# Four graph layers on one core: the broadcast attention terms kept tile by tile and head by head

**Trace summary.** One profiled execution on the slowest core, in us unless ns is written; L12 is line 12 of the kernel. 1 busy time (PEld: TensorE's weight loads), 2 busy tenths in 40 slices (PEclk: granted clock), 3 DMA queues, 4 the chain that ended last, 5 costly groups with the idle time before them and its releaser, 6 DMA issues.

```text
span 1291.8 us, 26291 instructions
## 1 busy us (share of the span) xinstructions
PE 1243.9 (96%) x8278; PEld 1026.0 (79%) x8278; DVE 982.3 (76%) x3896; ACT 1018.5 (79%) x2785; POOL 921.7 (71%) x1870
## 2 busy tenths in 40 slices
PE   6899999999999999999999999999999999999987
PEld 5677888787888888888888888888888887787775
DVE  2477787877877788888777878777888877787774
ACT  2588888887888888888888888888888888878842
POOL 4576777777787777778777877877877678676631
PEclk8999999999999999999999999999999999999999
DMA  6001111101111101111110011110011120000000
GB/s 207 2 26 34 34 42 34 30 21 42 42 42 42 34 18 33 42 42 42 42 42 20 23 42 42 42 42 26 10 33 42 33 67 20 23 26 18 18 33 25
DMA packets 43579, 47.84 MB, mean 37 GB/s; under 512 B 11184, under 2 KB 38960, under 8 KB 43440
## 3 DMA queue, kind: packets, MB, share of 16 engines
q1 hardware_dynamic: 41856, 44.44, 11.8%
q10 hardware_dynamic: 1584, 1.71, 0.5%
HBM read 37.62 MB, written 8.52 MB: 36 GB/s over the span
## 4 chain that ended last, share of the span: by engine, by line
PE 66%; ACT 11%; DVE 10%; POOL 9%; issue 2%; SPq 1%; DMA 1%; DVEq 0%; POOLq 0%
PE ps L545 11%; PE ps L557 9%; PE ps L607 8%; PE ps L564 7%; PE ps L649 7%; PE ps L661 5%; PE ps L670 4%; PE ps L620 4%; ACT z L773 4%; PE ps L585 3%; DVE z L843 3%; PE ps L636 3%; POOL val L496 2%; PE ps L599 2%; ACT z L697 2%; POOL z L474 2%
## 5 line engine op out<-in xcount | busy, mean ns | idle before, releaser
L474 POOL TENSOR_SCALAR z<-z,rec 128x256 f32<-128x256 f32 x768 | 362.5, 492 | 142.6 <-DVE rec L920 127.7
L773 ACT ACTIVATE z<-z,neg_max 128x256 f32<-128x256 f32 x512 | 253.9, 501 | 31.1 <-DVE neg_max L909 30.8
L545 PE MATMUL ps<-ident,z 128*128 128x128 f32 x1792 | 237.5, 274 | 8.8 <-POOL z L519 5.4
L545 PEld LDWEIGHTS ps<-ident,z 128*128 128x128 f32 x1792 | 204.2, 141 | 34.6 <-issue 10.0
L909 DVE CUSTOM_DVE_ANT_0 z<-ps,mask_n 128x256 f32<-128x256 f32 x512 | 185.3, 418 | 41.7 <-PE ps L620 37.3
L697 ACT ACTIVATE z<-z,cols 128x256 f32<-128x256 f32 x320 | 137.8, 499 | 23.4 <-DVE neg_max L850 23.2
L843 DVE CUSTOM_DVE_ANT_0 z<-pT,mask_t 128x256 f32<-128x256 f32 x256 | 147.9, 635 | 1.4 <-DMA pT<-passing 1.4
L761 ACT ACTIVATE pT<-ps 128x1024 f32<-128x1024 f32 x128 | 129.7, 1017 | 23.0 <-PE ps L636 12.1
L519 POOL TENSOR_SCALAR z<-z,neg_max 128x256 f32<-128x256 f32 x128 | 65.4, 521 | 89.8 <-ACT z L697 89.6
L564 PE MATMUL ps<-val,pT 128*128 128x259 f32 x512 | 124.8, 388 | 3.2 <-ACT pT L790 2.9
L767 ACT ACTIVATE z<-z,neg_max 128x256 f32<-128x256 f32 x256 | 126.7, 500 | 0.3
(11 more groups left out here) (87 smaller groups left out, 2606.4 us busy)
## 6 DMA issues: line engine op xcount, KB each, us to landing
pT<-passing SPq DMA_DIRECT2D x32, 512.0 KB, 4.4
x_in<-in_x SPq DMA_DIRECT2D x32, 256.0 KB, 5.1
qkT<-in_adj SPq DMA_DIRECT2D x32, 256.0 KB, 2.7
out<-x_run SPq DMA_DIRECT2D x32, 256.0 KB, 4.0
w_sb<-in_L_gnn_W SPq DMA_DIRECT2D x3, 256.0 KB, 8.0
w_sb<-in_L_gnn_W SPq DMA_DIRECT2D x1, 512.0 KB, 7.7
passing<-cols SPq DMA_DIRECT2D x32, 4.0 KB, 2.0
pT<-in_L_gnn_a ACTq DMA_DIRECT2D x2, 128.0 KB, 4.9
```

What stands on the lines that cost most here:

```text
L474: made = op.tensor_scalar(z[s][:, h % 4, t, :], z[s][:, h % 4, t, :], factor(h, t), 0.0, ALU.mult, ALU.add)
L545: done = tr(halves(b)[:, m, t * P:(t + 1) * P], z[s][:, h % 4, t, m * P:(m + 1) * P], ident[:])
L773: made = fn(z[s][:, h % 4, t, :], z[s][:, h % 4, t, :], ACT.Exp, scale=-1.0, bias=neg_max1[s][:, h, t:t + 1], accum_out=sum1[s][:, h, t:t ...
```

**Starting point.**

| | before |
|---|---|
| median of 3 runs | 1290.32 us (1289.22 to 1290.39) |
| the profiled execution: its own time, its span | 1293.55 us, 1291.8 us |
| PE busy | 1243.9 us, 96% |
| DVE busy | 982.3 us, 76%, 3896 instructions |
| ACT busy | 1018.5 us, 79% |
| POOL busy | 921.7 us, 71% |
| chain that ended last, by engine | PE 66%, ACT 11%, DVE 10%, POOL 9%, issue 2%, SPq 1%, DMA 1% |
| DMA packets | 43579, of them 11184 under 512 B |
| passing<-cols, 32 issues of 4.0 KB | 2.0 us to landing |
| pT<-passing, 32 issues of 512.0 KB | 4.4 us to landing |

**Task.**

```python
def _L2_gnn_ref(adj, x, W1, att_src1, att_dst1, b1, W2, att_src2, att_dst2, b2):
    def gat_layer(x, mask, W, a_src, a_dst, bias, concat):
        B, N, _ = x.shape
        H, F = a_src.shape
        xl = (x @ W).reshape(B, N, H, F)
        asrc = jnp.einsum('bnhf,hf->bnh', xl, a_src)
        adst = jnp.einsum('bnhf,hf->bnh', xl, a_dst)
        e = jax.nn.leaky_relu(asrc[:, :, None, :] + adst[:, None, :, :], NEG_SLOPE)
        e = jnp.where(mask[..., None], e, NEG_INF)
        attn = jax.nn.softmax(e, axis=1)
        out = jnp.einsum('bsdh,bshf->bdhf', attn, xl)
        ...
    h = jax.nn.elu(gat_layer(x, mask, W1, att_src1, att_dst1, b1, concat=True))
    h = gat_layer(h, mask, W2, att_src2, att_dst2, b2, concat=False)
    return h
```

**Change tried.**

`cols` is laid out with the term first ([P, 2, T, HEADS2]). The write to HBM puts the values in the order tile, head, row within the tile, where it was row by row with four heads side by side: its destination now has runs of one word, where it had runs of four. The broadcast is as it was. A head's 256 terms in `terms` are now two runs of 128 neighbouring words, 512 words apart, where they were 256 words with a stride of four. The row and mask operands of all `scores` calls are written as two runs of 128.

```diff
-        cols = per_slot("cols", [P, T, 2, HEADS2])
+        cols = per_slot("cols", [P, 2, T, HEADS2])
...
                 elif name == "wr2":
...
-                    sp.dma_start(passing[s].rearrange("(t p h) -> p t h", p=P, h=HEADS2), cols[s][:, :, 0, :]).then_inc(
-                        passed_out[s], 16)
+                    sp.dma_start(passing[s].rearrange("(t h p) -> p t h", p=P, h=HEADS2), cols[s][:, 0],
+                                 allow_slow_non_contiguous=True).then_inc(passed_out[s], 16)
...
-                    made = leaky(s, (first, first + 1), lambda t, h: cols[s][:, t, 1, h:h + 1])
+                    made = leaky(s, (first, first + 1), lambda t, h: cols[s][:, 1, t, h:h + 1])
...
-                        made = v.tensor_tensor_reduce(out=z[s][:, h, t, :], in0=row(h), in1=mask[:, t, :], scale=-1.0,
-                                                      scalar=HIGHEST, op0=ALU.add, op1=ALU.min,
+                        made = v.tensor_tensor_reduce(out=z[s][:, h, t, :].rearrange("p (r n) -> p r n", n=P), in0=row(h),
+                                                      in1=mask[:, t, :].rearrange("p (r n) -> p r n", n=P),
+                                                      scale=-1.0, scalar=HIGHEST, op0=ALU.add, op1=ALU.min,
                                                       accum_out=row_min[s][:, t, h:h + 1])
...
-                    scores(s, lambda h: halves(bank(turned, g))[:, 0, :], mask_t[s], (0,),
+                    scores(s, lambda h: halves(bank(turned, g))[:, 0, :].rearrange("p (r n) -> p r n", n=P), mask_t[s], (0,),
                            val[s][:, :, D + 1:D + 2])
...
-                    scores(s, lambda h: terms[s].rearrange("p (n h) -> p h n", h=HEADS2)[:, h], mask_t[s], (2 * n, 2 * n + 1), cols[s][:, :, 1, 2 * n:2 * n + 2])
+                    scores(s, lambda h: terms[s].rearrange("p (r h n) -> p h r n", h=HEADS2, n=P)[:, h], mask_t[s],
+                           (2 * n, 2 * n + 1), cols[s][:, 1, :, 2 * n:2 * n + 2])
...
-                    v.tensor_copy(cols[s][:, t, :, :], both(f"xl{t}", g)[:, :, D:D + HEADS2])
+                    v.tensor_copy(cols[s][:, :, t, :], both(f"xl{t}", g)[:, :, D:D + HEADS2])
```

More of the change, by code:

```diff
@@ L887, in _ @@
                     dve.wait_ge(pe_steps[s], at["rw4", g])
-                    scores(s, lambda h: halves(bank("rw4", g))[:, 0, :], mask_n[s], (0,), cols3[s][:, :, 1:2])
+                    scores(s, lambda h: halves(bank("rw4", g))[:, 0, :].rearrange("p (r n) -> p r n", n=P), mask_n[s], (0,), cols3[s][:, :, 1:2])
                 elif name in ("z2_0", "z2_1"):
```

**Outcome.** The kernel now needs 9.5% more time.

| | before | after |
|---|---|---|
| median | 1290.22 us | 1412.27 us (1409.08 to 1415.7, 4 runs) |
| ratio after to before | | 1.0949, 95% interval 1.093 to 1.0967 |
| profiled span | 1291.8 us | 1407.3 us |
| PE busy, for the same 8278 matmuls | 1243.9 us | 1279.5 us |
| DVE busy | 982.3 us | 933.4 us |

The page of the changed kernel: busy times, three lines of the 40 slices, the chain by engine and the head of its list by line, and the group that answers to the first of the earlier trace rows.

A forecast was written before the change was run, and what follows sets the result against it. TensorE was taken to bound most of the kernel, other engines' latencies only the two ends. Terms: -3.2 (reads at the end) - 1.0 (shorter queues) + 0.5 (write) = -3.7 us, giving 1286.6 us, 8 times in 10 within 1282.5 to 1290.8 us.

The forecast's parts named there:

- The reads: VectorE's 256 scoring instructions fall from 635 to 420–480 ns; 16 on the chain of the last 130 us save 3.2 us.
- TensorE has no room: Where TensorE is busy, nearly all VectorE time saved turns idle; shorter queues ahead of TensorE's small waits give 1 us.
- The price of the write: Write to HBM: 1,040 packets at 9.5 ns need 0.6 us of 16 engines, before 0.2, so 0.5 us later.
- Elsewhere there is slack: In graphs other than the last, the later broadcast costs nothing; only in the last does its 0.5 us reach the end.
- The way to the other side: Last graph: one-word packets at, say, 100 ns make the write some 6 us longer, on the chain, giving 1293.3 us.

**Why the prediction was wrong.**

I forecast 1286.6 us, 3.7 us faster. The kernel took 1412.27 us, 122 us slower. The main cause is the write of the attention terms to HBM in runs of one word. With the write alone put back to runs of four words, the rest of the change in place, the kernel took 1277.95 us; with the reads alone put back, and the word-wise write in place, it took 1381.15 us (one run), both against 1288.64 us for the kernel before on the same chip. The time from the issue of this write to the issue of the broadcast behind it, which waits for it, grew from 2.0 to 11.3 us (medians of the 32 graphs).

**The reads: right in mechanism, too small in worth.** I expected the scoring instruction to fall from 635 ns to between 420 and 480 ns. It took 440 ns, and VectorE's busy time fell by 49 us. I gave this 3.2 us in the last 130 us of the run and 1 us elsewhere, because TensorE was nearly always busy. With the old write, the rest of the change is worth 10.7 us. Two profiles of these kernels, 14.3 us apart and not taken side by side, show where: about 3 us of the 14.3 are gained before the write of graph 8 (counted from 0), 5.5 us between the writes of graphs 8 and 26 and 5.8 us from there to the end. "TensorE has no room" was the rounding of a row that says 9 for 90% and more (in 36 of its 40 slices, where I had counted 37): a graph took up to 38.3 us from one write to the next in the second half of the middle, and takes 37.4 to 37.7 us with the lighter VectorE.

**The price of the write: the step that failed.** I priced the longer write by the time that its packets keep the 16 DMA engines busy, 9.5 ns each, and got 0.5 us more. As to the packets that is about right: the 1,040 of them take 7.2 ns each after. But a waiting engine does not wait for the packets to be sent, it waits for the write to be complete. In one write of the changed kernel the packets are over 1.7 us after the issue, and SyncE goes on at 9.6 us; in others it goes on as late as 12.2 us. The row for it stood in the page before: a transfer of 4 KB took 2.0 us to landing, of which 272 packets at 9.5 ns account for 0.2 us. The term that I scaled was the small one, and the remainder I took for a constant.

The Trainium skill, page "DMA: Bandwidth & Descriptors", section "Anatomy of one DMA — SWDGE (gpsimd) path", puts most of a DMA's fixed cost down to the confirmation that the last byte has landed, and says that with HBM as the target it can be surprisingly long. The traces agree: about 8 us between the last packet and the release. This DMA is issued by SyncE, not by GpSimd. The same section of the Trainium skill gives about 2 us as the fixed cost, near constant; the 2.0 us of the kernel before fit, the 11.3 us after do not.

**Why it was late to complete.** It is not the number of one-word packets: with every word 64 bytes from the next, the same 1,024 packets in the same order let SyncE go after 2.8 us, and the kernel took 1282.02 us (one run), where before took 1291.98 us on that chip. It is where they lie. With 16 one-word packets in each 64 bytes of HBM, from 16 partitions, the write held SyncE for 11.3 us (9.9 and 10.4 us on the chip of the next figure); with eight, all from one partition, 6.0 us; with four packets of four words 2.0 us; with one 2.8 us. That is shown for these layouts. In the kernels of the 6.0 and the 2.8 us the broadcast read weights and not the written terms, but that is not what made them quick: the first graph's write, before any broadcast, took 9.3, 5.2 and 2.7 us in the dense, the half-filled and the spread layout. Why neighbouring words complete late stays open. That writes into the same piece of memory are done one after another is a reading that would suit it and that no run shows; the size of such a piece, how much it matters that the words come from several partitions, and whether the larger span of memory helps by itself, were not tried. The Trainium skill, page "DMA: Bandwidth & Descriptors", section "Specifications", says that below 512 bytes a transfer does a read-modify-write. No run here shows that step itself, and size alone does not explain the loss, since the words 64 bytes apart are as small.

**"Elsewhere there is slack": wrong twice.** I let the delay come on the end in the last graph alone.
- The slack was there for the broadcast but was spent: before, it was issued at 631.5 us, took some 4.4 us to land, and VectorE read it at 645.3 us, 9.4 us later. Nine to ten microseconds more used nearly all of that in the middle of the run, where VectorE waited 2.0 us for it in all, and more than all at the two ends: 24 us of waits at the start and 33 us at the end.
- I did not look at what stands behind the write on SyncE's list. SyncE takes its list in order, and while it waits for the write it cannot issue the store of a finished graph. Before, the store was issued at 631.9 us and VectorE overwrote that buffer at 642.6 us; after, it was issued 12.3 us behind the write and landed 5.2 us later, and VectorE waited 4.75 us for it. TensorE, whose next projection fills the PSUM bank that this instruction reads, stood still for 4.13 us. With the store placed ahead of the broadcast in graphs 8 to 26 and nothing made faster, these graphs took 674.7 us and the kernel 1340.63 us; with the old write, on the same chip, they took 674.3 us. The changed kernel took 734.2 us for them; it was not run again on that chip. But it says the same by itself: its order has the store ahead of the broadcast in 7 of the 18 graphs from 8 to 25, and these took 38.0 us each where the other 11 took 42.6. So nearly the whole loss in the middle went through the store.

**The clock was left out of the sum.** TensorE's granted clock fell after its stops: after one of 4.13 us the next 6 us ran at a mean of 0.72 of 2.4 GHz, and over the span the mean went from 0.992 to 0.961. Of the 115.5 us between the profiles 79.9 us are more idle time of TensorE, 35.6 us are the same matmuls taking longer.

The way to the other side that I named was this one, one-word packets that cost many times more, but with the packets as the cause, with one graph paying for it, and with 1293.3 us as its end. A delay of 9 us that recurs with each of 32 graphs, on a list that others share, should have been multiplied by the graphs whose slack it exceeds.

**What to carry to other kernels.**

Price a small transfer by its time from issue to the release of who waits for it, not by its packets, and doubt that this time stays when the layout of the target changes; one-word writes that are neighbours in HBM completed four times as late as the same writes 64 bytes apart. When a wait in an in-order list grows, list everything behind it with the slack of each: here the unrelated store cost nearly all that was lost in the steady part. And where TensorE shows 9 tenths everywhere, read its idle time in windows before calling another engine's time worthless: 49 us less of VectorE were worth 10.7 us here, with the old write.

**What the runs showed that I had not expected.**

- A 4 KB write to HBM held the engine that waited for it between 2.0 and 11.3 us (medians), by the length and the place of its runs, while its packets ran at 7.2 ns in the dense and in the spread layout alike.
- On one chip, the word-wise write took 9.9 and 10.4 us (medians, reads put back and store moved), where the changed kernel had 11.3 us in both of its profiles, one of them known to be from another chip.
- VectorE's scoring instruction on 256 words took 631 to 635 ns at a stride of four words and 438 to 444 ns in two runs of 128, so the stride alone cost about 190 ns. The break in the middle of the row cost nothing where it can be seen alone: the same instruction with its terms in PSUM took 420 ns in one run of 256 and 420 ns in two runs of 128.
